# Splitting the joined maxima of the attentions on GpSimd instead of VectorE

### Which function is being tuned?

```python
def proj(W, b):
    return (x @ W.T + b).reshape(B, S, H, hd).transpose(0, 2, 1, 3)
Q, K, V = (proj(Wq, bq), proj(Wk, bk), proj(Wv, bv))
scale = 1.0 / jnp.sqrt(jnp.float32(hd))
scores = jnp.einsum('bhqd,bhkd->bhqk', Q, K) * scale
attn = jax.nn.softmax(scores, axis=-1)
out = jnp.einsum('bhqk,bhkd->bhqd', attn, V)
out = out.transpose(0, 2, 1, 3).reshape(B, S, D)
return out @ Wo.T + bo
```

### What was edited?

VectorE keeps the joining reduction only. The two split instructions become three on GpSimd (scale into a f32 buffer, scale into the f16 high part, subtract), in program order before GpSimd's scaling and addition of the same stretch; `neg_max` has two slots. In the narrow attention, the scaling of chunk c comes behind the split of unit 4c+5, the addition behind that of unit 4c+6, and the last scalings behind all splits. Narrow attention (the wide one is changed alike, with MAX_UNIT for ROW_UNIT):

```diff
-        neg_max = sb("neg_max", [P, 16])
+        neg_max = sb("neg_max", [P, 2, 16])
+        neg_scaled = sb("neg_scaled", [P, 16])
...
-            def split_max(u):
+            def join_max(u):
                 dve.wait_ge(max_taken, 2 * TT * (u + 1))
-                nc.vector.tensor_reduce(neg_max[:, :], tile_max[:, u % 2, :, :, :].rearrange("p j q c -> p (j q) c"),
-                                        AX.X, ALU.max, negate=True).then_inc(neg_step, 1)
-                dve.wait_ge(neg_step, 2 * u + 1)
-                if u:
-                    dve.wait_ge(ring_ready, entry["turn", u - 1, 0] + 1)
-                nc.vector.tensor_scalar(max_parts[:, 0:16], neg_max[:, :], 1.0 / ROW_UNIT, None,
-                                        ALU.mult).then_inc(neg_step, 1)
-                dve.wait_ge(neg_step, 2 * u + 2)
-                nc.vector.scalar_tensor_tensor(max_parts[:, 16:32], neg_max[:, :], 1.0 / ROW_UNIT,
-                                               max_parts[:, 0:16], ALU.mult, ALU.subtract).then_inc(parts_ready, 1)
+                after(dve, parts_ready, u - 1)
+                nc.vector.tensor_reduce(neg_max[:, u % 2, :], tile_max[:, u % 2, :, :, :].rearrange("p j q c -> p (j q) c"),
+                                        AX.X, ALU.max, negate=True).then_inc(neg_ready, 1)
...
-            for c in range(LAST):
+            def split_max(u):
+
+                pool.wait_ge(neg_ready, u + 1)
+                nc.gpsimd.tensor_scalar(neg_scaled[:, :], neg_max[:, u % 2, :], 1.0 / ROW_UNIT, None,
+                                        ALU.mult).then_inc(split_step, 1)
+                if u:
+                    pool.wait_ge(ring_ready, entry["turn", u - 1, 0] + 1)
+                nc.gpsimd.tensor_scalar(max_parts[:, 0:16], neg_max[:, u % 2, :], 1.0 / ROW_UNIT, None,
+                                        ALU.mult).then_inc(split_step, 1)
+                pool.wait_ge(split_step, 2 * u + 2)
+                nc.gpsimd.tensor_tensor(max_parts[:, 16:32], neg_scaled[:, :], max_parts[:, 0:16],
+                                        ALU.subtract).then_inc(parts_ready, 1)
...
+            for u in range(UNITS):
+                split_max(u)
+                if u > G and u % G == 1:
+                    scale_out(u // G - 1)
+                if u > G and u % G == 2:
+                    add_y(u // G - 1)
+            for g in range(G - 1):
+                scale_last(g)
```

More of the change, by code:

```diff
@@ L610, in narrow_attention @@
         max_taken = sem("max_taken")
-        neg_step = sem("neg_step")
+        neg_ready = sem("neg_ready")
+        split_step = sem("split_step")
         parts_ready = sem("parts_ready")
@@ L904, in _ @@
                 if p % TT == TT - 1:
-                    split_max(p // TT)
+                    join_max(p // TT)
                 s = p - OFF
@@ L924, in _, with scale_out @@
             nc.gpsimd.memset(inverse_all[:, :, :], 0.0).then_inc(inverse_clear, 1)
-            for c in range(LAST):
+            def split_max(u):
[9 more added lines that the diff above has]
+                                        ALU.subtract).then_inc(parts_ready, 1)
+            def scale_out(c):
                 pool.wait_ge(inverse_in, 64 * (c + 1))
@@ L929, in _, with add_y @@
                                             ALU.mult).then_inc(scaled, 1)
+            def add_y(c):
                 pool.wait_ge(ring_taken, entry["y", c, len(Y_STEPS) - 1] + 1)
@@ L932, in _, with scale_last @@
                 nc.gpsimd.tensor_tensor(x[:, at], x[:, at], y_sb[:, :], ALU.add).then_inc(x_ready, 1)
-            for g in range(G - 1):
+            def scale_last(g):
                 pool.wait_ge(last_in[g], 64)
@@ L1444, in _, with split_max @@
             nc.gpsimd.memset(m_rows[:, :, :, :], 0.0).then_inc(consts_set, 1)
+            def split_max(u):
+                pool.wait_ge(neg_ready, u + 1)
+                nc.gpsimd.tensor_scalar(neg_scaled[:, :], neg_max[:, u % 2, :], 1.0 / MAX_UNIT, None,
+                                        ALU.mult).then_inc(split_step, 1)
+                if u:
+                    pool.wait_ge(ring_ready, entry["turn", u - 1, 0] + 1)
+                nc.gpsimd.tensor_scalar(max_parts[:, 0:16], neg_max[:, u % 2, :], 1.0 / MAX_UNIT, None,
+                                        ALU.mult).then_inc(split_step, 1)
+                pool.wait_ge(split_step, 2 * u + 2)
+                nc.gpsimd.tensor_tensor(max_parts[:, 16:32], neg_scaled[:, :], max_parts[:, 0:16],
+                                        ALU.subtract).then_inc(parts_ready, 1)
+            split_max(0)
             for s in range(STEPS):
+                if s % TT == TT - 1 - OFF % TT and s // TT + 1 < UNITS:
+                    split_max(s // TT + 1)
                 if s > TT and s % TT == SCALE_STEP:
```

### What did one profiled run look like?

One profiled execution on the slowest core, in us unless ns is written; L12 is line 12 of the kernel. 1 busy time (PEld: TensorE's weight loads), 2 busy tenths in 40 slices (PEclk: granted clock), 3 DMA queues, 4 the chain that ended last, 5 costly groups with the idle time before them and its releaser, 6 DMA issues. The chain is left out here.

```text
span 4307.3 us, 74226 instructions
## 1 busy us (share of the span) xinstructions
PE 3808.1 (88%) x30090; PEld 1337.5 (31%) x30090; DVE 3399.3 (79%) x3555; ACT 2663.3 (62%) x4847; POOL 405.2 (9%) x315
## 2 busy tenths in 40 slices
PE   5888888788888887899999999999889788888889
PEld 2222223222222232233333333333244222222243
DVE  6999993699999546698988889898411499999465
ACT  2999995269999821345445444545433279999734
POOL 1000000100000024000000000000012200000035
PEclk6999998889999988899999999999889789999989
DMA  2000000210000010000000000000121200000111
GB/s 66 2 5 5 2 5 10 60 15 5 2 5 5 9 52 7 1 6 6 11 6 6 6 11 6 6 11 6 50 47 32 45 11 5 2 5 5 34 48 42
DMA packets 54767, 71.27 MB, mean 17 GB/s; under 512 B 20608, under 2 KB 32528, under 8 KB 53776
## 3 DMA queue, kind: packets, MB, share of 16 engines
q1 hardware_dynamic: 53856, 65.40, 5.9%
q10 hardware_dynamic: 576, 1.18, 0.1%
HBM read 55.41 MB, written 8.00 MB: 15 GB/s over the span
## 5 line engine op out<-in xcount | busy, mean ns | idle before, releaser
L874 DVE TENSOR_REDUCE att_tile_max<-psum 128x2 f32<-128x1024 f32 x1536 | 1746.3, 1220 | 39.1 <-PE psum L722 38.9
L858 ACT ACTIVATE att_probs<-psum 128x512 f32<-128x512 f32 x3072 | 1630.8, 597 | 113.8 <-PE psum L734 77.9
L753 PE MATMUL psum<-att_probs,v_ext 128*32 128x256 f32 x12288 | 985.2, 393 | 29.1 <-ACT att_o_sb L843 29.1
L1355 ACT ACTIVATE att_probs<-psum,exp_scale 128x512 f32<-128x512 f32 x1024 | 620.6, 689 | 573.1 <-PE psum L1252 573.0
L722 PE MATMUL psum<-k_all,q_all 24*128 24x512 f16 x3072 | 627.2, 406 | 246.2 <-DVE att_tile_max L874 186.7
L1374 DVE TENSOR_REDUCE att_tile_max<-psum 128x2 f32<-128x1024 f32 x512 | 627.2, 1225 | 191.0 <-PE psum L1233 182.5
L734 PE MATMUL psum<-q_all,k_all 26*128 26x512 f16 x3072 | 676.8, 388 | 3.6
L1403 DVE TENSOR_TENSOR att_sums<-att_sums,att_probs 128x1024 f32<-128x1024 f32 x448 | 559.2, 1251 | 21.8 <-ACT att_probs L1355 21.7
L1269 PE MATMUL psum<-att_probs,att_v_all 128*64 128x512 f32 x2048 | 495.4, 605 | 0.0
L722 PEld LDWEIGHTS psum<-k_all,q_all 24*128 24x128 f16 x3072 | 145.7, 91 | 929.1 <-DVE att_tile_max L874 840.5
L753 PEld LDWEIGHTS psum<-att_probs,v_ext 128*32 128x32 f32 x12288 | 244.8, 108 | 381.7 <-issue 314.4
(11 more groups left out here) (319 smaller groups left out, 2865.7 us busy)
## 6 DMA issues: line engine op xcount, KB each, us to landing
moe_gate<-gates_dram SPq DMA_DIRECT2D x64, 256.0 KB, 3.2
att_inverse_all<-inv SPq DMA_DIRECT2D x64, 128.0 KB, 3.0
experts_w<-in_l_w SPq DMA_DIRECT2D x24, 256.0 KB, 5.8
k_all<-k SPq DMA_DIRECT2D x36, 96.0 KB
q_all<-q SPq DMA_DIRECT2D x36, 96.0 KB
k<-proj_parts SPq DMA_DIRECT2D x12, 256.0 KB, 2.1
q<-proj_parts SPq DMA_DIRECT2D x12, 256.0 KB, 2.3
att_inverse_all<-inv SPq DMA_DIRECT2D x36, 64.0 KB
```

Source lines behind the costliest of these rows:

```text
L753: mm = nc.tensor.matmul(psum[32 * j:32 * j + 32, O_BANK, at], v_ext[:, kt, 4 * g + j, :], probs[:, 4 * (s % SLOTS) + j, at], start=kt == 0 ...
L858: nc.scalar.activation(probs[:, 4 * (s % SLOTS) + j, :], psum[:, bank(("score", s, j)), :], ACT.Exp, scale=float(8 ** -0.5) / HALF_SCALE * ...
L874: nc.vector.tensor_reduce(tile_max[:, (p // TT) % 2, j0:j0 + 2, i // CH, i % CH], psum[:, 2 * (n % 2):2 * (n % 2) + 2, :], AX.X, ALU.max). ...
L1355: nc.scalar.activation(probs[:, 4 * (s % SLOTS) + j, :], psum[:, bank(("score", s, j)), :], ACT.Exp, scale=exp_scale).then_inc(ring_taken, 1)
```

### What were the times without the change?

| | us |
|---|---|
| time before, median of 3 runs (4306.65 to 4313.66) | 4311.85 |
| the profiled execution's own time | 4309.18 |
| its span in the profile | 4307.3 |
| TensorE busy | 3808.1 (88%) |
| VectorE (DVE) busy | 3399.3 (79%) |
| ScalarE (ACT) busy | 2663.3 (62%) |
| GpSimd (POOL) busy | 405.2 (9%) |

### What was expected?

The prediction took VectorE to bound the narrow attentions and TensorE to be busy nearly throughout the wide one. Savings of 18 + 3 + 2 = 23 us led to 4289 us, range 4278 to 4302.

### Did it help?

The edit saved 0.62% of the run time.

The changed kernel takes 4282.36 us (median of 4 runs, 4279.92 to 4285.61) against 4309.25 us for the kernel before in the same comparison: a ratio of 0.9938, 95% interval 0.9927 to 0.9950, or 26.9 us less. A second comparison gave 4279.83 against 4306.64 us, ratio 0.9940 (0.9924 to 0.9957).

The account below looks back on a forecast made before the run.

Parts of the forecast that it names:

- What bounds the kernel there.: Narrow attentions: VectorE sets the pace, its 1536 maximum reductions taking 1746.3 us with only 39.1 us idle before them.
- The next reduction starts 0.4 us earlier in each of 45 units, 18 us.: Narrow attentions, behind the join: without two small VectorE instructions, about 0.4 us a unit in 45 of 48 units, 18 us.
- The collisions, a third of a microsecond each, 3 us.: Narrow attentions, three units each: split meets GpSimd's addition to x, taking 1.14 us; a third of nine microseconds counted, 3 us.
- The wide attention, at most 2 us.: Wide attention: TensorE is busy 1229 of 1240 us, so VectorE's relief is worth at most 2 us.
- The sum of 23 us: Whole kernel: the gains 18 + 3 + 2 us added up to 23 us.
- What was added is off the path.: GpSimd's three split operations: under 1.5 us with waits, within some 3.4 us from the join's end to the turn.
- the prediction's way to the other side: Narrow turns: split over 4 us, TensorE stands about 1 us in 48 units, near 4330 us; slower by over 0.2%: 0.04.

### Why was the prediction right, and where a size was off?

The main cause of the outcome is VectorE's time between the large reductions of the narrow attentions, which set the pace. Taking the two split instructions off it shortened an ordinary unit from 36.87 to 36.45 us, and three units an attention, those in which GpSimd's addition to x had held a split instruction, by 1.33 us. Over the three attentions that is 28.5 us between the profiled executions, of which 1.8 are one dip of TensorE's clock; the median fell by 26.9 us, from 4309.25 to 4282.36 us. Two small reductions put back on VectorE, with the split left on GpSimd, lengthened the ordinary unit by their own 0.58 us and brought the time to 4313.2 us.

*What bounds the kernel there.* The prediction took VectorE as the pace-maker of the narrow attentions because it sat idle only 39.1 us before their 1536 reductions. That held, and still holds after the change: 39.0 us.

*The next reduction starts 0.4 us earlier in each of 45 units, 18 us.* Right: 0.42 us, 19 us.

*The collisions, a third of a microsecond each, 3 us.* This is the term that was mis-sized. Nine times, three an attention, the split met GpSimd's addition to x. The prediction saw that a split instruction took 1.14 instead of 0.17 us where GpSimd added to x, but discounted it by two thirds, because TensorE was late with its scores there. It was not late enough, as two rows of the kernel before show:

```profile
621.13 0.39 PE L722 MATMUL psum<-k_all,q_all 24*128 24x512 f16 x2
622.02 0.39 PE L722 MATMUL psum<-k_all,q_all 24*128 24x512 f16 x2
```

These are the scores of the next two reductions. The first were there at 621.52, before the held instruction began at 621.84, and the next reduction could start only at 622.90. With the collisions alone removed, by letting the addition wait for the split, each of the nine units became 0.97 us shorter (the one with a clock dip by more), the whole of 1.14 - 0.17, and the kernel took 4299.12 against 4309.26 us. So some 8 us of the change come from there (9 x 0.91, as the 0.42 us of an ordinary unit is counted above) and not 3. A reader could have seen it in the trace of before: behind such a split the interval from join to join was 37.84 us in five of the nine cases, 0.97 over the 36.87 of an ordinary one (behind the split read here it was 38.54, as the last such unit of an attention is longer in itself). One of the nine units was another 2.0 us longer in the profiled execution, 1.8 of it a dip of TensorE's clock, which the prediction did not have.

*The wide attention, at most 2 us.* With the change there alone the kernel took 4310.75 against 4309.26 us, ratio 1.0001 (0.9991 to 1.0010): no gain that can be seen, where TensorE is busy 1229 of 1240 us. The 2 us were an upper bound that was added as if it were a value.

The sum of 23 us stood 4 us under the 26.9 measured: 5 too little for collisions, 2 too much for the wide attention, 1 too little for the units. So it stood close in part because two of its errors went opposite ways.

*What was added is off the path.* Right: the split ends 1.08 us after the start of the join, where the prediction estimated under 1.5 us for it, and TensorE loads the maxima 3.1 us after that start. The leeway was less than the 3.4 us from the join's end that the prediction read from the trace of before, for two reasons: with VectorE relieved the turn itself comes 0.4 us sooner, and in the last unit of each attention the load comes 2.4 us after the start of the join. With 1.8 us of memset ahead of each split the kernel took 4282.89 us beside 4279.83 us. With 3.5 us ahead of it, TensorE waited at all 48 turns and the kernel took 4388.95 us in its one run. So the prediction's way to the other side, a late split at the turn, was real, and dearer than its 4330 us. The waiting as such cost 0.54 us a unit, some 24 us; most of the rest was time at the lower TensorE clock behind it.

*Why the small instructions were held.* In the trace of before, GpSimd's addition, which reads two SBUF tensors, ran from 621.68 to 622.95, and the scalar_tensor_tensor that started at 621.84, the second split instruction, ended at 622.98. The tensor_scalar ahead of it was held once, for 1.17 us, where the addition had started first. Large reductions that ran beside the same addition in the changed kernel were not: three in 3.49 us.

The Trainium skill, page "SBUF — State Buffer", section "Who interferes with whom", states that a VectorE instruction with two SBUF inputs contends with a GpSimd instruction that reads SBUF, that tensor_scalar can contend in its two-port modes, and that tensor_reduce never does on trn2. The traces agree: held from 0.17 to 1.14 us in the first case, 1.17 us in the second (in which mode it ran the trace doesn't show), and no holding of the reductions.

### What carries over to other kernels?

Where one engine sets the pace with a row of large instructions, price every small one between them by the distance between the starts of the large ones, at the unit where the work repeats, and compare units with each other: a unit 0.97 us longer than its neighbours shows a collision at its full price. Before moving a link of a chain to a slower engine, measure the time until its consumer asks for it, at the unit where that is shortest; inside that time the slower engine is free, beyond it each unit pays. And an addition on GpSimd that becomes ready just when VectorE does two-input work is better ordered behind it: here one wait instruction brought 10 of the 27 us.

### What did the runs show of the hardware that was not expected?

A short stop of TensorE can cost far more than itself. In the kernel before, a 1.19 us wait was followed by some 7 us at the lower level and a unit 1.8 us longer; in another execution with the same narrow attentions the same wait was followed by none. With two small reductions put back on VectorE, one of many waits of 1.00 us was followed by two windows of 4 us at 0.55 and 0.60, and a unit of 39.01 instead of 37.43 us, with no addition of GpSimd near it. With the split delayed by 3.5 us, a 1.82 us wait at the last turn of an attention was followed by the lower level, 1.2 GHz, from about 666 to 724 us in the first attention, where its last products end, though TensorE was busy 9.74 to 10.00 of each 10 us from 670 to 720; 22 to 29 us were lost behind the last join in each of three attentions. TensorE waited at the turns of the other units of that kernel too (1.09 us in most of them), and only six of the 45 intervals between joins were lengthened by another 1.8 to 2.0 us; in windows of 4 us there the granted clock was 0.50 to 0.68. Which waits are followed by a dip, and why the clock stays low in one case for 58 us and in the other for 7, the runs don't show.

Holding goes both ways. In the wide attention VectorE also adds up exponentials from SBUF, and the first tensor_scalar of the split on 16 columns took 1.16 us in the median there, 0.25 us in the narrow attentions. The timeline of the changed kernel:

```profile
1811.70 1.22 DVE L1418 TENSOR_TENSOR att_sums<-att_sums,att_probs 128x1024 f32<-128x1024 f32 x1
1811.87 1.16 POOL L1463 TENSOR_SCALAR att_neg_scaled<-att_neg_max 128x16 f32<-128x16 f32 x1 [81.30 <-DVE att_neg_max L1402]
```

VectorE's addition started first, and GpSimd's instruction ended 0.11 us after it. It costs nothing here, as the turn comes at 1820.18.
